# Token rounding moved to the end of head 4, and GpSimd's half of the remainder to the start of head 5, in a gated cross-attention and expert kernel

**Profiler page.** How to read it: one execution, slowest core, us unless ns; L and a number is a source line. 1 busy time by engine, 2 the same in 40 slices (tenths; PEclk the granted TensorE clock), 3 DMA queues, 4 the chain that set the end, 5 groups by cost and what they waited for, 6 DMA issues and landing times. The chain is left out here.

```text
span 1015.8 us, 23567 instructions
## 1 busy us (share of the span) xinstructions
PE 905.9 (89%) x6288; PEld 835.3 (82%) x6288; DVE 688.8 (68%) x1846; ACT 661.1 (65%) x1699; POOL 691.7 (68%) x1045
## 2 busy tenths in 40 slices
PE   4899999898989899898989898989898968989996
PEld 4789989797978888797979797979797957889985
DVE  5666677667676767585858585867675755867765
ACT  5778787676676758585858585867575754255643
POOL 3876676857576767676767666767667684677576
PEclk9999999999999989899999898999898979999998
DMA  6656586434343424242424243434253454899692
GB/s 198 166 109 171 148 157 163 87 75 96 56 115 57 108 54 115 55 115 48 115 53 113 52 105 67 105 65 101 56 101 64 87 117 133 256 303 298 195 298 98
DMA packets 255700, 123.79 MB, mean 122 GB/s; under 512 B 213740, under 2 KB 235487, under 8 KB 255584
## 3 DMA queue, kind: packets, MB, share of 16 engines
q1 hardware_dynamic: 244864, 101.18, 43.4%
q0 software_dynamic: 8064, 21.25, 5.7%
q10 hardware_dynamic: 2656, 0.14, 0.2%
HBM read 39.87 MB, written 33.63 MB: 72 GB/s over the span
## 5 line engine op out<-in xcount | busy, mean ns | idle before, releaser
L513 POOL TENSOR_TENSOR pn<-prob,rinv 128x333 f32<-128x333 f32 x256 | 185.2, 747 | 209.0 <-DVE rinv L1075 208.4
L520 POOL TENSOR_TENSOR pl<-pn,ph 128x333 f16<-128x333 f32 x256 | 199.3, 802 | 0.9 <-ACT ph L670 0.8
L670 ACT ACTIVATE ph<-prob,rinv 128x333 f16<-128x333 f32 x256 | 134.5, 587 | 45.3 <-DVE rinv L1075 45.3
L1243 PE MATMUL ps_g<-w_hi,ln_hi 128*128 128x512 f32 (+1 forms) x192 | 85.5, 445 | 60.2 <-POOL ln_lo L462 60.2
L872 DVE SCALAR_TENSOR_TENSOR v_lo<-ps_g,vscale,v_hi 128x512 f16<-128x512 f32 (+1 forms) x96 | 71.9, 749 | 99.1 <-ACT v_hi L662 99.1
L676 ACT ACTIVATE prob<-ps_s,nmax 128x333 f32<-128x333 f32 x128 | 69.3, 542 | 91.7 <-DVE nmax L878 91.6
L1243 PE MATMUL ps_ar<-pth,v_hi 128*128 128x256 f16 (+1 forms) x384 | 108.9, 284 | 1.2 <-DVE o_lo L1038 1.2
L1243 PE MATMUL ps_ar<-ptl,v_hi 128*128 128x256 f16 (+1 forms) x384 | 106.6, 278 | 0.0
L1243 PE MATMUL ps_ar<-pth,v_lo 128*128 128x256 f16 (+1 forms) x384 | 106.5, 277 | 0.0
L688 ACT ACTIVATE o_hi<-ps_ar,bvs 128x256 fp32r<-128x256 f32 x128 | 61.5, 481 | 53.7 <-PE ps_ar L1243 48.8
L1243 PEld LDWEIGHTS ps_g<-w_hi,ln_hi 128*128 128x128 f32 (+1 forms) x192 | 36.7, 191 | 69.3 <-issue 51.8
(11 more groups left out here) (391 smaller groups left out, 3240.4 us busy)
## 6 DMA issues: line engine op xcount, KB each, us to landing
xin<-by_first SPq DMA_DIRECT2D x32, 130.0 KB
xin<-by_second SPq DMA_DIRECT2D x14, 260.0 KB
x_all<-in_x_dram SPq DMA_DIRECT2D x7, 512.0 KB, 4.8
rows_turned<-x2t_hi SPq DMA_DIRECT2D x13, 256.0 KB, 2.4
rows_turned<-x2t_lo SPq DMA_DIRECT2D x13, 256.0 KB, 2.4
w_hi<-rows_turned SPq DMA_DIRECT2D x13, 256.0 KB, 3.4
w_lo<-rows_turned SPq DMA_DIRECT2D x13, 256.0 KB, 4.0
x_all<-by_first SPq DMA_DIRECT2D x12, 260.0 KB
```

The costliest lines, as they stand in the source:

```text
L513: pool.tensor_tensor(pn[:, i, 0:KEYS], prob[:, h % 2, i, 0:KEYS], rinv[:, h % 2, i:i + 1].to_broadcast([P, KEYS]), ALU.mult).then_inc(norm ...
L520: pool.tensor_tensor(pl[:, h % 2, i, 0:KEYS], pn[:, i, 0:KEYS], ph[:, h % 2, i, 0:KEYS], ALU.subtract).then_inc(pl_ready, 1)
L670: act.activation(ph[:, par, i, 0:KEYS], prob[:, par, i, 0:KEYS], ACT.Identity, scale=rinv[:, par, i:i + 1]).then_inc(ph_ready, 1)
L1243: mm = pe.matmul(out, a, m, start=first and n == 1, stop=last and n == 3 * len(pairs))
```

**Starting point.**

| what | value |
|---|---|
| median of three runs | 1016.04 us (1012.89 to 1018.23) |
| the profiled execution | 1017.57 us, span from first to last instruction 1015.8 us |
| TensorE matmuls busy | 905.9 us (89%) |
| VectorE / ScalarE / GpSimd busy | 688.8 / 661.1 / 691.7 us |
| TensorE's mean granted clock over the span | 0.951 of full speed |

**Reference program.**

```python
xn = layernorm(media, gamma_media, beta_media)      # 77 rows
ln = layernorm(latents, gamma_lat, beta_lat)        # 256 rows, latents = plain layernorm of x
q  = ln @ Wq + bq
k, v = split(concat([xn, ln]) @ Wkv + bkv)          # 333 keys
attn = softmax(q * DH**-0.5 @ k.T)                  # per head
x  = x + tanh(g_xattn) * (concat_heads(attn @ v) @ Wo + bo)
x  = x + tanh(g_ffn) * expert_ffn(layernorm(x))
```

**Change tried.** ScalarE's `tokens_hi` moves behind `turned_tokens` in the step, and the tables put it one head earlier: the end of head 4 in place of the middle of head 5 (in batch 0, the end of head 5 in place of the middle of head 6). GpSimd's `tokens_lo` moves to the very start of its step, ahead of `pn`, in the same head as before (5; in batch 0, 6). VectorE's and TensorE's orders are the same.

```diff
-FIRST = dict(recip=1, z0=2, z12=3, turn0=4, turn1=5, hi=6, lo=6, media=4)
-LATER = dict(recip=0, z0=1, z12=2, turn0=3, turn1=4, hi=5, lo=5, media=3)
+FIRST = dict(recip=1, z0=2, z12=3, turn0=4, turn1=5, hi=5, lo=6, media=4)
+LATER = dict(recip=0, z0=1, z12=2, turn0=3, turn1=4, hi=4, lo=5, media=3)
...
                 s = HEADS * b + h
 
+                if h == _when(b)["lo"] and _live(b + 1, BATCH):
+                    tokens_lo(b + 1, 1 - q)
                 pool.wait_ge(rinv_ready, 2 * (s + 1))
...
                     mask_groups(b)
                     copy_rows(b)
-                if h == _when(b)["lo"] and _live(b + 1, BATCH):
-                    tokens_lo(b + 1, 1 - q)
                 if h == 6 and _live(b - 2, ROUTED):
...
                     copy_info(b)
-                if h == _when(b)["hi"] and _live(b + 1, BATCH):
-                    tokens_hi(b + 1, 1 - q)
                 if _live(s, STEPS):
...
                     if h == _when(b)["turn%d" % c] and _live(b + 1, BATCH):
                         turned_tokens(b + 1, c)
+                if h == _when(b)["hi"] and _live(b + 1, BATCH):
+                    tokens_hi(b + 1, 1 - q)
                 if h == 6 and _live(b - 1, ROUTED):
```

**Outcome.** Faster: a run takes 3.6% less time than it did.

The changed kernel took 978.4 us (median of four runs, 977.5 to 979.8) against 1015.0 us before (one run more than the three known ahead); the ratio is 0.964, 95% interval 0.961 to 0.967. The profiled execution took 979.8 us, with a span of 978.1 us against 1015.8 us.

A forecast was written before the change was run, and what follows sets the result against it. TensorE, the busiest engine, was taken as held by waits for GpSimd's ln_lo. Twelve batches at 3.75 - 2.0 = 1.75 us, plus 1.5, gave 22.5 us off the median 1016.04: 993.5 us, range 971 to 1009.

The forecast's parts named there:

- the forecast proper: Whole kernel: TensorE's clock falls again in the new wait, 985 to 1005 us, chance 0.72.
- the first rival: TensorE's new wait before head 7's scores: too short to lower the clock, up to 45 us gained, 971 us; chance 0.15.
- The wait and its cause: TensorE before the next batch's value projection: its 4.95 us wait for ln_lo comes from GpSimd's order, and goes.
- What is late next: Head 7's scores: rstd 1.0 us later, so a 3.2 us wait for q_lo; scores 3.75 us earlier in the mean batch.
- What is given back: TensorE from head 7's scores on: clock falls after the new wait, costing 2.0 us a batch, bounds none and 2.8.
- The nearest row: Last batch, head 7's scores: a 2.74 us wait for q_lo, then clock 0.50 for 6 us; taken as evidence of a fall.
- The small places: TensorE's waits for ln_lo in batches 0 and 2, 1.84 and 1.08 us: 1.5 us gained together.
- ScalarE's half at nothing: ScalarE's earlier ln_hi delays head 5's o_hi by at most 0.65 us, covered by a 1.18 us margin: no cost taken.

The follow-up runs named there:

- GpSimd's half alone: The kernel before with only GpSimd's tokens_lo moved to the start of head 5, ScalarE's rounding left in the middle of head 5: 991.0 us, ratio 0.973.
- the loop written out: The changed kernel with the batches of the loop written out on all engines, nothing else changed: 963.9 us, ratio 0.951.
- moving the first alone: The changed kernel with GpSimd's deviations2 (ve and rstd) ahead of head 5's products, behind ln_lo: 979.6 us, ratio 0.963.
- both: The changed kernel with GpSimd's deviations2 and mask_groups (ve, rstd, choice) ahead of head 5's products, behind ln_lo: 949.1 us, ratio 0.932.
- ScalarE's half alone: The changed kernel with GpSimd's tokens_lo put back behind head 5's products and routing, ScalarE's rounding kept at the end of head 4: 1021.0 us, ratio 1.004.
- GpSimd's half with unused matmuls: The kernel before with only GpSimd's tokens_lo moved, plus 6 unused matmuls at the start of head 7 in twelve batches: 975.8 us, ratio 0.960.

**Why the prediction was right, and where it was off.**

The measured 978.4 us lies below the 985 to 1005 us of the forecast proper, a clock that falls; it is inside the range because that was drawn down to the first rival's 971. So the direction and the path were foreseen, and the size of one term was not.

**The wait and its cause: right.** TensorE waited for GpSimd's order, shown by the two halves alone. `ln_lo` at the start of head 5 removed the wait in all twelve batches.

**What is late next: right.** `rstd` came 1.07 us later counted from head 6's scores (forecast 1.0), and the scores wait for the `q_lo` behind it. TensorE's idle time is 0.57 + 2.43 = 3.0 us a batch (forecast 3.2, as one wait). VectorE's wait for `rstd`, forecast at 54 us in all, was 30.7, since its own remainder took 3.1 us ahead of it; GpSimd's half alone has the 55.7. The step of head 6, summed over the twelve batches, fell from 154.0 to 109.1 us, 45 us; the forecast was 12 x 3.75 = 45 us.

**What is given back: the term that was mis-sized.** I took 2.0 us a batch, 24 us, for a clock that falls again; only two of the twelve waits brought it down, and each cost about 1.6 us (the step of head 7 was 7.7 in place of 6.1 us), 3 us in all. The nearest row was one wait of 2.74 us in the last batch, and one row is too few. At that same place the changed kernel waits 2.74 us and its clock falls again; the stretch of the earlier trace rows there is now

```profile
785.40:791.40 6.00, 4.63 (x21) 3.51 (x21) 1.64 (x5) 5.09 (x13) 6.00 (x8) 0.72 0.46 70
```

In the twelve batches, waits of 2.2 to 3.0 us sometimes bring the clock down and mostly do not (two of twelve with the change, none of eleven from batch 4 on with the loop written out). The page "TensorE: Matmul & The Clock Gate" of the Trainium skill (section "HAM oscillation — how this bites in real kernels") describes a loop that pays at each turn, with a wait for a transfer of some 3 to 5 us in each. GpSimd's half alone, with waits of 2.8 to 3.1 us, behaves so in eleven of twelve batches, the whole change in two. The first rival, the clock that stays, with 971 us and a chance of 0.15, was nearer than the forecast.

**What kept it from 971: not foreseen.** Turns of the loop gave back 3 x 1.9 us (1.5 in the first step of the batch, 0.4 in the second), shown by writing the loop out. The part behind the attention took 1.8 us more, and the cause of that stays open.

**The small places: low by 2 us.** Batches 0 and 2 gained 2.1 and 1.35 us, where 1.5 was taken for both together.

Sum by the trace: 45 - 3.2 - 5.6 + 3.5 - 1.8 = 37.9 us, against 37.7 us of span.

**ScalarE's half at nothing: near for that half alone, wrong beside GpSimd's.** I counted its 0.65 us on ScalarE and found cover. Its price is on VectorE, whose remainder starts later and takes 3.1 us, and TensorE waits 0.57 us for it. Its worth beside GpSimd's half, 13 us by a clock that falls in two batches and not in eleven, is one that no step of mine contained.

**What to carry to other kernels.**

An instruction that waits only for its turn is found by comparing when its input was ready with when its engine came to it; before moving it, list every later instruction that stands between the old and the new place and ask who waits for those. When a wait is bought off, look at the whole stretch of the waiting engine up to the next thing that others need: here `rstd` and `choice` stood one behind the other, and moving the first alone gained nothing, both 29 us. And price a wait on TensorE with the slow matmuls behind it; whether these go with a shorter wait is best bracketed, not taken from one row.

**What the runs showed of the hardware that was not expected.**

VectorE's subtraction with two SBUF operands (`ln_lo`, 128x334) takes 0.51 us with no tensor operation of GpSimd beside it, and can take several times that when it runs into one. Durations over the 15 batches (min/median/max in ns), the kernel before:

```profile
L854 DVE TENSOR_TENSOR ln_lo<-lnf,ln_hi x15: 506/508/812, 61.7 to 766.5; 128x334 fp32r<-128x334 f32 x15
```

the changed kernel:

```profile
L854 DVE TENSOR_TENSOR ln_lo<-lnf,ln_hi x15: 498/3121/3170, 61.6 to 731.6; 128x334 fp32r<-128x334 f32 x15
```

and ScalarE's half alone:

```profile
L854 DVE TENSOR_TENSOR ln_lo<-lnf,ln_hi x15: 498/2250/2300, 59.8 to 770.0; 128x334 fp32r<-128x334 f32 x15
```

In the changed kernel it starts at 338.19, 0.39 us into GpSimd's second row transfer, is not done when the bias addition and GpSimd's own `ln_lo` follow, and ends at 341.34, 0.4 us after the last of these. Without `ln_lo` next to it, it is 0.87 us shorter, which is about that instruction's 0.91 us. The transfer alone does not slow it: with the loop written out it starts 0.25 us into it and takes 0.50 us, as here in batch 4:

```profile
238.31 0.97 POOL L504 DMA_INDIRECT by_first<-raw,to_d  x1 [0.30 <-issue]
...
238.56 0.50 DVE L852 TENSOR_TENSOR ln_lo<-lnf,ln_hi 128x334 fp32r<-128x334 f32 x1
```

A start 0.14 us later goes with 2.6 us more. The Trainium skill ("GPSIMD Engine Reference", section "Specifications") says that the two engines share their SBUF interfaces and contend when VectorE's instruction has two SBUF inputs. The rows agree, and add that VectorE lost by the length of the GpSimd tensor operations that followed.

TensorE's waits and the granted clock behind them: single waits of 2.8 to 3.1 us were followed by a clock below full speed (2.4 GHz) in eleven of twelve batches (GpSimd's half alone). Waits of 0.5 to 0.6 and of 2.2 to 2.4 us with some 3.4 us of matmuls between them were in two of eleven (the change, batches 3 to 13), single waits of 2.66 to 2.96 us in none of eleven (the change written out), waits of 1.4 to 1.7 us in none of twelve (GpSimd's half with unused matmuls). The length of the wait alone does not order these rows, and what decides between them stays open. Engines at the turn of a loop stood still for 1.9 us (ScalarE) and 2.8 us (VectorE) in the changed kernel, and no longer when the loop was written out.
